# Another order for the opening and first groups, eight products of zeros at the start, and loads reordered

**Profile.** The page is one execution under the profiler, slowest core; times in us unless marked ns, Lnnn a source line. Parts: engine busy times, 40 slices in busy tenths (PEclk is TensorE's granted clock), DMA queues, the critical chain, the costliest instruction groups (busy, mean ns, idle before and its releaser), DMA issues.

```text
span 1131.6 us, 28897 instructions
## 1 busy us (share of the span) xinstructions
PE 1111.8 (98%) x6639; PEld 991.7 (88%) x6639; DVE 881.1 (78%) x1863; ACT 731.3 (65%) x1678; POOL 716.5 (63%) x894
## 2 busy tenths in 40 slices
PE   8889999999999999999999999999999999999997
PEld 7778988888988998898898899889889889988986
DVE  6567778778877877887787787787778778778776
ACT  5566666676666666667666666666766666666663
POOL 6655766666676676666667667666766766665560
PEclk9999999999999999999999999999999999999999
DMA  7655344444434435444443443444444344343320
GB/s 242 216 159 136 96 120 120 107 121 122 115 101 119 120 98 129 114 102 125 117 119 97 125 120 98 118 120 108 119 123 118 97 120 121 87 106 110 101 78 29
DMA packets 199625, 132.77 MB, mean 117 GB/s; under 512 B 153640, under 2 KB 157992, under 8 KB 199600
## 3 DMA queue, kind: packets, MB, share of 16 engines
q1 hardware_dynamic: 194048, 114.90, 37.1%
q0 software_dynamic: 5120, 16.78, 5.2%
q10 hardware_dynamic: 432, 0.80, 0.2%
HBM read 123.99 MB, written 8.40 MB: 117 GB/s over the span
## 4 chain that ended last, share of the span: by engine, by line
PE 94%; DVE 3%; POOL 1%; issue 1%; ACT 1%; DMA 0%; POOLq 0%; DVEq 0%; ACTq 0%
PE bT L576 12%; PE bO L420 9%; PE bO L421 9%; PE bO L422 9%; PE bQ L422 8%; PE bQ L420 8%; PE bQ L421 8%; PE two_banks L421 7%; PE two_banks L422 6%; PE two_banks L420 6%; PE bK L422 3%; PE bK L420 3%; PE bK L421 3%; PE bW L551 2%; PE bK L563 1%
## 5 line engine op out<-in xcount | busy, mean ns | idle before, releaser
L723 ACT ACTIVATE pt<-bT 128x512 fp32r<-128x512 f32 x321 | 190.7, 595 | 200.5 <-PE bT L576 200.5
L1162 DVE CUSTOM_DVE_ANT_0 pr<-two_banks,mask,small 128x640 f32<-128x640 f32 x256 | 225.4, 880 | 55.2 <-PE two_banks L422 53.2
L1024 DVE TENSOR_TENSOR pt<-bT,pt 128x512 fp32r<-128x512 f32 x321 | 220.2, 687 | 44.1 <-ACT pt L723 38.8
L860 ACT ACTIVATE pr<-pr,small 128x640 f32<-128x640 f32 x256 | 211.3, 825 | 6.8 <-DVE small L1162 6.8
L1488 POOL TENSOR_SCALAR small<-small 128x1 f32<-128x1 f32 x64 | 15.1, 236 | 250.6 <-ACT kwork L853 250.3
L576 PE MATMUL bT<-ident,pr 128*128 128x128 f32 x1280 | 171.3, 273 | 1.0 <-DVE pt L1024 1.0
L420 PE MATMUL two_banks<-kT,qT 128*128 128x320 f32 x512 | 163.0, 318 | 2.4 <-DVE qT L1024 1.5
L421 PE MATMUL two_banks<-kT,qT 128*128 128x320 f32 x512 | 158.0, 309 | 0.0
L422 PE MATMUL two_banks<-kT,qT 128*128 128x320 f32 x512 | 157.7, 308 | 0.0
L576 PEld LDWEIGHTS bT<-ident,pr 128*128 128x128 f32 x1280 | 147.1, 140 | 10.2 <-DVE pt L1024 1.2
L420 PE MATMUL bO<-pt,vs 128*128 128x512 f32 x315 | 123.3, 391 | 0.7 <-DVE acc L1184 0.7
(11 more groups left out here) (282 smaller groups left out, 2819.0 us busy)
## 6 DMA issues: line engine op xcount, KB each, us to landing
xs<-xT_scratch SPq DMA_DIRECT2D x62, 512.0 KB, 4.5
kraw<-in_kc SPq DMA_DIRECT2D x1024, 16.0 KB
mask<-mask_scratch SPq DMA_DIRECT2D x64, 256.0 KB, 3.7
rope<-rope_scratch SPq DMA_DIRECT2D x62, 256.0 KB, 3.9
wraw<-in_wo SPq DMA_DIRECT2D x31, 256.0 KB, 2.6
wraw<-in_wq SPq DMA_DIRECT2D x28, 256.0 KB, 2.6
wraw<-in_wkv SPq DMA_DIRECT2D x28, 128.0 KB, 2.4
out<-acc SPq DMA_DIRECT2D x8, 256.0 KB, 2.7
```

Of the source, the lines that this page charges most:

```text
L723: return nc.scalar.activation(dst, src, ACT.Copy)
L860: nc.scalar.activation(pr[:, h, :], pr[:, h, :], ACT.Exp, bias=mins[:, h:h + 1], scale=-1.0, accum_out=sums[:, m, h:h + 1]).then_inc(exp_d ...
L1024: return nc.vector.tensor_tensor(dst, src, hi.bitcast(FP32), ALU.subtract)
L1162: nc.vector.tensor_tensor_reduce(out=pr[:, h, :].rearrange("p (a n) -> p a n", a=2), in0=bS, in1=mask[:, m, :].rearrange("p (a n) -> p a n ...
```

**Starting point.**

| | before |
|---|---|
| time, median of 3 runs | 1133.72 us (1133.57 to 1134.26) |
| profiled execution, its own time | 1133.49 us |
| its span | 1131.6 us |
| TensorE busy | 1111.8 us (98%) |
| VectorE busy | 881.1 us (78%) |
| ScalarE busy | 731.3 us (65%) |
| GpSimd busy | 716.5 us (63%) |
| TensorE busy by stretch: 0 to 10, 10 to 20, 20 to 30, 30 to 40 us | 5.50, 10.00, 9.68, 8.11 us |
| 40 to 50, 50 to 60, 60 to 70, 70 to 80 us | 10.00, 8.50, 7.14, 8.82 us |
| 80 to 90, 90 to 100, 100 to 120, 120 to 140 us | 9.95, 10.00, 18.61, 20.00 us |

**Task.**

```
x1 = x + x @ W.T + 2 * sum_e gates[e] * (x @ A[e].T) @ B[e].T     # gates: softmax of the top 2 of 8 logits x @ Wr.T (+5 on one)
q = rope(rmsnorm(x1 @ Wq.T)); k = rope(rmsnorm(x1 @ Wk.T)); v = x1 @ Wv.T      # 32 query heads, 8 key heads, width 128
k_all = concat(k_cache[block_table], k); v_all = concat(v_cache[block_table], v)   # 512 cached keys + 128 new ones
probs = softmax(where(valid, q @ k_all.T / sqrt(128), -1e30))
out = x1 + (probs @ v_all) @ Wo.T
```

**Change tried.** Loads: the first row of x is followed by a part of W, row 2 and the other parts of W, and only then by the integers and reals. GpSimd clears a tile, and TensorE multiplies it by itself eight times (into a bank that is written afresh later) before the first `h_products`; GpSimd does the identity additions in one go. ScalarE calls Sin once on a spare value ahead of the opening's results, does two of the four `x1_out` before the sine and two between sine and cosine, and calls Exp on a spare value after four `x1_hi`. Row 7's `base` stands ahead of row 6's, and `q_T` of group 1 ahead of two `lora`. In group 0 the projections, transposes and probability parts stand in another order, and the transposes of row 7 move to the turn behind it. The load of one weight part moves ahead of a load of keys.

```diff
 STEPS = (KVH - 1) * PAIRS
 UNITS = REP * TILES // 4
 CTX = 4 * HD
+WARM = 8
 HL = ER + EXPERTS
 EPS = 1e-6
 MASKED = 1e30
...
         angle_ready, sin_ready, cosarg_ready, cos_ready = (
             sem(n) for n in ("angle_ready", "sin_ready", "cosarg_ready", "cos_ready"))
         rope_ready, rope_out, mrow_out = sem("rope_ready"), [sem(f"rope_out{b}") for b in range(ROWS)], sem("mrow_out")
-        out_stored, tail_clear = sem("out_stored"), sem("tail_clear")
+        out_stored, tail_clear, zeros_ready = sem("out_stored"), sem("tail_clear"), sem("zeros_ready")
         def wait(eng, s, n):
...
                 sp.dma_start(w0raw[c], w0[c]).then_inc(w0_in[c], 16)
             load_x_row(0)
+            load_w0(0)
+            load_x_row(2)
+            load_w0(1)
+            load_w0(2)
+            load_w0(3)
             sp.dma_start(ints[:, :], whole).then_inc(whole_in, 16)
             sp.dma_start(reals[:, :], real).then_inc(real_in, 16)
-            load_w0(0)
-            load_w0(1)
-            load_x_row(2)
-            load_w0(2)
-            load_w0(3)
             for b in range(4, ROWS):
                 load_x_row(b)
             sp.dma_start(lbraw, lb).then_inc(lb_in, 16)
...
                 sp.dma_start(wraw[:, 0, QW:QW + 2 * HD],
                              wkv[at(s + PAIRS)].rearrange("a p n -> p (a n)")).then_inc(wqkv_in, 16)
+            def load_next_wqkv(s):
+                wait(sp, wq_lo, s)
+                wait(sp, wkv_lo, s)
+                load_wqkv(s)
             def load_wo(s):
                 sp.dma_start(wraw[:, 1, 0:QW], wo[at(s + PAIRS)].rearrange("a p n -> p (a n)")).then_inc(wo_in, 16)
...
                     b = ((t + 1) % PAIRS) * 2 + j
                     load_x(b, j)
                     load_tables(b, j)
+                    first = isinstance(t, int) and t == 0
+                    if first and j == 1:
+                        load_next_wqkv(t + 1)
                     wait(sp, kc_lo, g + 1)
                     load_keys((t + 1) // PAIRS, b, j)
-                    first = isinstance(t, int) and t == 0
                     if first and j == 0:
                         sp.wait_ge(first_wo_lo, REP)
...
                         load_mask(1, 1)
                         for b2 in range(4, ROWS):
                             store_x1(b2)
-                    if j == (1 if first else 0) and wqkv_on:
-                        wait(sp, wq_lo, t + 1)
-                        wait(sp, wkv_lo, t + 1)
-                        load_wqkv(t + 1)
+                    if j == 0 and wqkv_on and not first:
+                        load_next_wqkv(t + 1)
                     if j == 1 and wo_on:
                         wait(sp, wo_lo, t)
                         load_wo(t)
...
             def turn(t, wqkv_on, wo_on, j0=0):
                 for j in range(j0, 2):
                     scores(t, j, 0)
+                    if isinstance(t, int) and t == 0:
+                        x1_T(7)
                     out_proj(t, j, 3, False, -2)
                     probs_T(t, j, 3, -1)
                     probs_T(t, j, 4, -1)
...
                 x1_T(4)
                 x1_T(5)
                 scores(0, 0, 2)
-                q_T(0, 0)
                 x1_T(6)
+                kv_proj(0, 0, True)
                 probs_T(0, 0, 0)
                 probs_T(0, 0, 1)
                 scores(0, 0, 3)
-                x1_T(7)
-                kv_proj(0, 0, True)
+                q_T(0, 0)
                 probs_T(0, 0, 2)
+            pe.wait_ge(zeros_ready, 1)
+            for i in range(WARM):
+                nc.tensor.matmul(bW[:, 0:P], kwork[:, 0, :], kwork[:, 0, :], start=True, stop=True)
             for b in range(ROWS):
                 h_products(b)
             pe.wait_ge(ident_ready, 1)
...
                 x1_T(b)
             kv_proj(-1, 0, False)
             q_proj(-1, 1, False)
+            base(7)
             base(6)
-            base(7)
             k_new_T(-1, 1)
+            q_T(-1, 1)
             lora(7)
             lora(6)
             kv_proj(-1, 1, False)
-            q_T(-1, 1)
             first_group()
             turn(0, True, True, 1)
             with pe.Fori(1, STEPS) as t:
...
                 x1_hi(4)
                 x1_hi(5)
                 k_cache_hi(0, 0)
-                values_new_hi(0, 0)
-                exps(0, 0, 2)
-                q_T_hi(0, 0)
                 x1_hi(6)
                 probs_hi(0, 0, 0)
+                exps(0, 0, 2)
                 probs_hi(0, 0, 1)
+                q_T_hi(0, 0)
+                values_new_hi(0, 0)
                 exps(0, 0, 3)
-                x1_hi(7)
                 kv_out(0, 0)
                 probs_hi(0, 0, 2)
                 wqkv_take(0)
...
                     probs_hi(t, j, 3, -1)
                     k_square(t, j)
                     probs_hi(t, j, 4, -1)
+                    if isinstance(t, int) and t == 0:
+                        x1_hi(7)
                     first = isinstance(t, int) and t == 0
                     if j == 1 and wqkv_on and not first:
...
                     k_cache_hi(t, j)
                     q_T_hi(t, j)
                     values_new_hi(t, j)
+                    if j == 1 and wqkv_on and first:
+                        wqkv_take(1)
                     probs_hi(t, j, 0)
                     if j == 0 and wo_on:
                         wo_take(t - 1)
...
                     probs_hi(t, j, 2)
                     exps(t, j, 3)
                     kv_out(t, j)
-                    if j == 1 and wqkv_on and first:
-                        wqkv_take(1)
-            for b in range(4):
-                x1_out(b)
+            nc.scalar.activation(spare, half[:, 0:1], ACT.Sin)
             k_cache_hi(-1, 1)
+            x1_out(0)
+            x1_out(1)
             act.wait_ge(c_lo, 2)
             act.wait_ge(angle_ready, 1)
             nc.scalar.activation(sint, ang, ACT.Sin).then_inc(sin_ready, 1)
+            x1_out(2)
+            x1_out(3)
             act.wait_ge(cosarg_ready, 1)
             nc.scalar.activation(cost, turns, ACT.Sin).then_inc(cos_ready, 1)
-            nc.scalar.activation(spare, half[:, 0:1], ACT.Exp)
             for b in range(4):
                 x1_hi(b)
+            nc.scalar.activation(spare, half[:, 0:1], ACT.Exp)
             act.wait_ge(mrow_out, 16)
             kv_out(-1, 0)
...
             for h in range(REP):
                 first_wo_take(h)
             k_new_hi(-1, 1)
+            q_T_hi(-1, 1)
             x1_out(7)
             x1_out(6)
             kv_out(-1, 1)
-            q_T_hi(-1, 1)
             first_group()
             turn(0, True, False, 1)
             with act.Fori(1, STEPS - 1) as t:
...
                 k_rope(0, 0)
                 head_min(0, 0, 1)
                 q_sum(0, 0)
-                q_add(0, 0)
                 k_new_lo(0, 0)
                 x1_lo(4)
                 x1_lo(5)
                 head_min(0, 0, 2)
+                q_add(0, 0)
+                probs_lo(0, 0, 0)
+                head_min(0, 0, 3)
                 q_T_lo(0, 0)
                 x1_lo(6)
-                probs_lo(0, 0, 0)
                 probs_lo(0, 0, 1)
-                head_min(0, 0, 3)
-                x1_lo(7)
                 probs_lo(0, 0, 2)
             def turn(t, j0=0):
...
                     head_min(t, j, 0)
                     probs_lo(t, j, 3, -1)
                     probs_lo(t, j, 4, -1)
+                    if isinstance(t, int) and t == 0:
+                        x1_lo(7)
                     add_out(t, j, 3, -2)
                     sum_inverses(t, j)
                     k_rope(t, j)
...
             def rest(dst, src, hi):
                 return nc.gpsimd.tensor_tensor(dst, src, hi.bitcast(FP32), ALU.subtract)
+            nc.gpsimd.memset(kwork[:, 0, :], 0.0).then_inc(zeros_ready, 1)
             nc.gpsimd.memset(half, -0.5).then_inc(half_ready, 1)
             nc.gpsimd.memset(ident[:, :], 0.0).then_inc(pool_step, 1)
             pool.wait_ge(pool_step, 1)
...
                         wqkv_rest(t + 1)
                     values_cache_lo(t, j)
-            add_identity(0)
+            for c in range(KT):
+                add_identity(c)
             lengths()
-            add_identity(1)
-            add_identity(2)
-            add_identity(3)
             page_rows()
             table_weights()
             gather_values(0, 0, 0)
```

**After the run.** The edit saved 0.58% of the run time.

The changed kernel takes 1127.32 us (median of 4 runs, 1126.61 to 1127.66), against 1133.72 us before. The ratio is 0.9942 with a 95% interval of 0.9929 to 0.9954. The profiled execution has a span of 1125.2 us instead of 1131.6 us, 6.4 us less. In this part groups and rows are counted from 0 as in the code, so that the turned queries which `q_T(-1, 1)` makes and the first scores of attention use are those of group 0 (the parts ahead and the recorded expectations call them group 1's).

The account below looks back on a forecast made before the run. The prediction took TensorE, busy for 98% of the span, to bound the kernel. Its terms of 2.0, 1.6, 0.8 and 2.0 us summed to 6.4 us saved, giving 1127.3 us, with a range of 1123.5 to 1130.7 us.

Parts of the forecast that it names:

- The start: First products: zeros take TensorE's slow part during its wait for data; three rows about 1 us shorter each; counted 2.0 us.
- The wait behind the sine: TensorE's 1.9 us wait for the split of x1: moving table loads off that path was counted at 1.6 us.
- The fall of the clock: Matmuls behind that wait, 0.63 us instead of 0.39: without the gap the dip may vanish, worth 1.6 us; half counted, 0.8.
- The groups: First groups: other work before waits for turned queries, row 7's transposes and scores, 5.6 us together; counted 2.0 us.
- The way in which it could have ended slower: Row 7's later split holds SyncE; opening gains only 1 us, new 4 us waits at 80 to 120 us: 1136.7 us; slower 0.05.

**Why the sum was right and three of its terms were not.**

The main cause of the 6.4 us is that waits of TensorE between 35 and 100 us were shortened or had other work put in front of them, in two parts. ScalarE's new order in the opening together with the exchange of rows 6 and 7 gave 3.3 us: with them alone the kernel before took 1130.36 us, against 1133.66 us without on the same chip. The order of the first groups with the early load of weights gave 2.7 us: with them alone put back the changed kernel took 1130.02 us instead of 1127.32. The start gave nothing. The forecast was 1127.3 us. That it hit the total is luck: it counted 2.0 us for the start that were not there, and too little for the rest.

- **The start, forecast at 2.0 us, gave none.** With the old load order and no products of zeros the kernel took 1126.59 us. The forecast held that products of zeros take the slow part upon them and make three rows about 1 us shorter each, and the stage with them. Row 0 still took 2.15 us; rows 1 and 2 took 0.8 us less each (row 1 1.23 us instead of 2.02). But row 4 landed only at 10.97 us, and row 0's product with W began at 14.69 us instead of 14.74. The loads bounded the stage in the changed kernel; the forecast named them ("the last rows still have to arrive") and did not ask when. Behind the stage VectorE's routing chain, which leads to the low-rank product, did not get shorter either, as the forecast had feared. It got 0.5 us longer: an operation of the rope's angles, which stand in VectorE's order between the gates and the split of the gated operands, took 3.37 us instead of 1.77, and row 0's low-rank product began at 30.37 us instead of 29.84. The Trainium skill, page "TensorE: Matmul & The Clock Gate", section "What's actually happening", says that activity releases the clock from its lower level. The traces agree: behind 3.78 us of zeros the eight matmuls of a row were down to 1.23 us in the row behind row 0, and without zeros only behind row 2.
- **The wait behind the sine, forecast at 1.6 us, was sized right but needed another part of the change.** From row 0's low-rank product to the first projection the changed kernel needs 1.8 us less. With ScalarE's order alone the projection began 1.71 us earlier, but TensorE then waited 1.42 us for the rope tables in front of row 6's product, and the gain was 2.2 us (1131.87 us, against 1134.05 on the same chip) for the 2.4 us that the forecast counts for wait and clock together. With rows 6 and 7 exchanged besides it was 3.3 us. The forecast did not count the exchange at all.
- **The fall of the clock, counted at 0.8 us, cost next to nothing by itself in the kernel before.** It did come from the idle time: with the gap filled by repeated transposes the granted clock of 40 to 45 us was 1.00 instead of 0.66 (1.00 is the 2.4 GHz level, and the matmuls of 0.63 us ran at the 1.2 GHz one). Yet the kernel took 1133.81 us, against 1134.05 on the same chip, since a wait of 1.41 us for the rope tables appeared. The timed executions agree: in 4 of the 32 of the kernel before that stand beside the experiments the mean granted clock was 1.000 and not 0.997 to 0.999, and they took only 0.4 to 0.7 us less than the median on their chip. The failed step is that half of the time lost at the lower clock comes back when the clock does. In the changed kernel the same stretch gave 1.57 us (2.83 less 1.26), because the exchange had removed that wait.
- **The groups, forecast at 2.0 us, gave 2.7 us.** The forecast had the new order put other work before waits of 2.4, 1.7 and 1.5 us, in front of turned queries, row 7's transposes and the first scores. All three returned to the tenth when the groups were put back. Part of the gain is one that the forecast did not name: a load of weights ahead of a load of keys. With it late again the kernel took 1128.58 us, 1.3 us more. It lets GpSimd finish those weights before it needs to turn to the next queries: it multiplies them at 92.06 us instead of 93.89.
- **The way in which it could have ended slower did happen, but small.** The forecast feared that row 7's later split holds SyncE in front of its store and the loads behind it, and put new waits of 4 us on that. SyncE was held there until 72.75 us. The load of weights behind it was issued at 75.43 us, ScalarE waited 2.00 us for it, and TensorE 0.64 us for ScalarE; with the old start the same wait was 1.5 us. VectorE also waited 1.97 us for a mask, but that load was issued at 64.52 us, ahead of row 7's store. And the forecast did not have the largest piece: one VectorE operation that has a median of 0.324 us took 3.49 us. In all, the lead fell from 7.66 us to 4.43 us between group 2's query projection and group 1's products with values, 0.8 us of it in front of row 7's split, 1.5 us behind the long operation and 0.8 us behind the load of weights; 1.6 us came back at the next queries, where the kernel before waits 1.39 us and the changed one does not.

That long VectorE operation reads two tensors from SBUF and ended at 75.7 us, 0.16 us after GpSimd's two multiplications. The same happened in two more kernels with the new order of groups, to a neighbouring operation with two SBUF inputs (3.14 and 3.40 us, ending 0.1 us after GpSimd's), and in none with the old. The Trainium skill, page "GPSIMD Engine Reference", section "Key points", says that GpSimd shares its SBUF interfaces with VectorE, and that they contend when a VectorE instruction has two SBUF inputs; the traces agree. No run here moved GpSimd's work away from it, so this cause is read from the traces and not shown by an experiment, and so is the share of each piece in the 3.2 us given back. The operation of the rope's angles that took 3.37 us instead of 1.77 runs beside GpSimd's splits of weights in both kernels; whether it was held in the same way was not tested.

**What to carry to other kernels.**

Before you price a faster or earlier piece of work, look at what the next two steps of the same engine wait for: here a filled gap, a higher clock and faster rows each ran into a wait that had been hidden behind them. A stage that ends when its last load lands, as the start did here with 287 GB/s over its first 10 us, is not shortened by speeding up the engine that consumes the loads. And a sum that comes out right proves none of its terms; undo them one at a time.

**What was not expected of the hardware.**

The clock can fall in one kernel and not in another behind the same idle times. In the kernel before, and with ScalarE's order alone, TensorE waits 1.02 to 1.03 and 1.69 to 1.71 us between 60 and 71 us, and the granted clock stays at 1.00. With rows 6 and 7 exchanged the same waits come 1.8 us earlier than with ScalarE's order alone (1.01 and 1.71 us), and the windows there read:

```profile
66.00:68.00 2.00, 1.35 (x8) 1.38 (x9) 2.00 (x4) 0.65 (x2) 0.00 (x0) 0.74 0.93 317
68.00:70.00 2.00, 2.00 (x11) 2.00 (x11) 0.53 (x3) 1.40 (x3) 0.00 (x0) 0.50 1.00 386
70.00:72.00 2.00, 2.00 (x15) 1.76 (x13) 1.30 (x3) 1.65 (x4) 0.00 (x0) 0.91 0.48 180
```

Again the loss is partly covered: the wait of 1.01 us for the split of the probabilities, which stood behind it, is gone there. With the order of the first groups alone put back in the changed kernel the same two waits and the same fall stand in the trace (0.81, 0.50 and 0.83 in the same windows). The changed kernel waits only 1.06 us there, in front of group 1's first scores, and its clock stays at 1.00. What decides between the kernels stays open, and it need not be the kernel: the mean granted clock of the timed executions of one and the same kernel goes from 0.998 to 1.000 here.
